# GpSimd's judging of a group between the halves of its last search step, and two pieces of TensorE's work in another order around the flags

## The chip, the cores and the metric

The kernel runs on one core of a Trainium2 chip. The metric is the device time of one execution in microseconds; three executions of the kernel before are shown, with their median.

## The reference, cut to what matters

One layer of cross attention with a top-k selection, and behind it a feed-forward layer with eight experts:

```
x: 4 x 256 x 128, ctx: 4 x 1601 x 128, 16 heads of 8
Q, K, V = norm(x) Wq + bq, ctx Wk + bk, ctx Wv + bv
scores  = Q K / sqrt(8)                        # per batch and head 256 x 1601
keep the 800 highest of the 1601 in each row, softmax over them, times V
x = x + (heads) Wo + bo
y = norm(x); expert = argmax(y Wr); inter = gelu(y W1[expert] + b1[expert])
out = x + norm_affine(inter Wf + bf + y)
```

There are 4 x 16 x 256 rows of 1601 scores. In each the exact threshold of the 800 highest has to be found, and this search is most of the work.

## The kernel before, in words

A tile is 128 rows of scores of one head (128 x 1601); a group is four tiles, two heads with two halves of the 256 rows; there are NG = 32 groups, B = 4 batches. The five engines each run an order of work that is written out by hand; they meet through semaphores alone. The main loop has one step for each s from 3 to 31, and at any time four groups are under way. In step s:

- TensorE computes the scores of group s (`scores(s, k)`, line 1158, four pieces of at most 512 columns into PSUM) and, for group s − 3, the transposed scores with the masks added to them (`weights`, called by `exps`, lines 1104 and 1107), the value products (`values_of(g, h)`, line 1122, one per half of a group), the sum over partitions of the parts (`add_parts`, line 1131) and the flags (`marks(g)`, lines 1142 and 1144: how many rows of the group have failed, as four counts and a sum).
- VectorE evicts each tile of scores (`evict(s, k)`, line 1740). For group s − 2 it copies what lies at or below a reach (`select(g, k)`, line 1541), takes the eight highest of each of seven segments (`candidates(k)`, line 1547), and `order(g)` finds from these the threshold of each row (lines 1555 to 1579). For group s − 3 it reads the flags (`fetch`, line 1745), repairs rows that failed (`verify`), and writes the threshold of tiles 1 to 3 for ScalarE (`cuts`, line 1775) and a mask of tile 0 (`mask`, line 1770).
- ScalarE counts for group s − 1, in three rounds of four tiles, how many scores lie above a trial value (`count(g, r, k)`, line 841), and for group s − 3 makes the masks of tiles 1 to 3 (line 864), the exponentials (line 854), and copies out of PSUM (`copy_parts`, line 873, `heads_out`, line 879).
- GpSimd computes, from each count, the next trial value: `first_step` (line 606), `after_first` with `weigh` (lines 592 to 611, with a power in line 596), `second_step` (lines 625 to 634), `third_step` (lines 642 to 648, which writes the reach that `select` waits for). `highest(g)` (lines 583 to 588) prepares the row maxima that SP sends through memory as `tops`. `judge(g)` (lines 655 to 668, eleven short instructions) decides from the thresholds of `order(g)` which rows have failed; it waits for `order(g)` and TensorE's `marks(g)` waits for it.
- SP starts all transfers: keys and queries of the coming heads (lines 438 and 439) and `tops` (lines 444 and 450).

Around the change the order is this. GpSimd: `third_step(g, 0)`, `third_step(g, 1)`, `highest(g)`, `judge(g - 1)`, and then the first step of the next group. Each of the two halves of `third_step` waits for two tiles of ScalarE's third round. TensorE, at the turn from one step to the next: the last exponent pieces, `add_parts`, `scores(s + 1, 0)`; then `marks(s - 3)`, `values_of(s - 4, 1)`, `exps(s - 3, 0, 3)`, `add_parts(s - 4, 1)`, `scores(s, 1)`. ScalarE's `copy_parts(s - 4, 1)` waits for these value products, and stands ahead of `mask(s - 3, 1)` and `count(s - 1, 1, 0)`. VectorE: `select(s - 2, 0)`, `candidates(0)`, `fetch(s - 3)`, `select(s - 2, 2)`, `verify(s - 3)`, `cuts`, `mask(s - 3, 0)`, `evict(s, 0)`, `candidates(2)`, `select(s - 2, 1)`, `evict(s, 1)`, and, after the other tiles, `order(s - 2)` and `evict(s, 3)`.

Of the kernel before, what the change touches and what calls it, by code (L numbers as in the profile page):

```python
# [37 lines left out]
NG = B * H * QT // G  # L38
# [31 lines left out]
def build(nc, x, ctx, ctxT, WqT, bq, WkT, bk, WvT, bv, WoT, bo, WrT, W1, b1, Wf, bf, gamma, beta,  # L70
          ident_in, blocks_in, heads_in, ranks_in, firsts_in, adds_in, picks_in, out):
    with ExitStack() as es:
# [338 lines left out]
        def col(t, n=1):  # L411
            return slice(t, t + n)
# [151 lines left out]
        def _(pool):  # L564
# [36 lines left out]
            def first_step(g, h):  # L601

                pool.wait_ge(s_cnt[0], G * g + (h + 1) * QT)
                for j in range(QT):
                    t = g * G + h * QT + j
                    pool.tensor_scalar(trial[:, col(t)], sgn[0][:, col(t)], nunit[:, col(t)], base[:, col(t)],  # L606
                                       ALU.mult, ALU.add).then_inc(s_thr[1], 1)

            def after_first(g):

                pool.tensor_scalar(f_off[:], sgn[0][:, col(g * G, G)], -1.0, AIMED, ALU.mult, ALU.add)
                pool.drain()  # L612
                weigh(f_off[:])
# [24 lines left out]
            def third_step(g, h):  # L638

                pool.wait_ge(s_cnt[2], G * g + (h + 1) * QT)  # L640
                c, q = col(g * G + h * QT, QT), col(h * QT, QT)
                pool.tensor_scalar(f_up[:, q], sgn[0][:, c], -STRETCH, 2 * STRETCH * (LEAST - TOPK + NK / 2), ALU.mult, ALU.add)  # L642
                pool.drain()  # L643
                pool.tensor_scalar(f_up[:, q], f_up[:, q], 0.0, None, ALU.max)
                pool.drain()  # L645
                for j in range(QT):
                    t, k = g * G + h * QT + j, h * QT + j
                    pool.tensor_scalar(reach[:, col(g % 2 * G + k)], f_up[:, col(k)], unit[:, col(t)], trial[:, col(t)],  # L648
                                       ALU.mult, ALU.add).then_inc(s_thr[3], 1)

            def judge(g):

                pool.wait_ge(s_top, g + 1)
                t4 = thr[:, col(g * G, G)]
                pool.tensor_tensor(early[:], low[:], trial[:, col(g * G, G)], ALU.subtract)
                pool.tensor_tensor(full[:], seg8[:], t4, ALU.subtract)
                pool.tensor_tensor(tied[:], nxt[:], t4, ALU.subtract)
                pool.tensor_scalar(found[:], t4, 0.0, None, ALU.is_gt)
                pool.drain()
                pool.tensor_scalar(early[:], early[:], 0.0, None, ALU.is_lt)  # L660
                pool.tensor_scalar(full[:], full[:], 0.0, -LOST, ALU.is_lt, ALU.mult)
                pool.tensor_scalar(tied[:], tied[:], 0.0, LOST, ALU.is_equal, ALU.add)
                pool.drain()
                pool.tensor_tensor(early[:], early[:], found[:], ALU.mult)
                pool.drain()
                pool.tensor_tensor(early[:], early[:], full[:], ALU.mult)
                pool.drain()
                pool.tensor_tensor(bad[:], early[:], tied[:], ALU.add).then_inc(s_badr, 1)  # L668
# [39 lines left out]
            def query_parts(b):  # L708

                pool.wait_ge(s_qf, b + 1)  # L710
                if b >= 2:
                    pool.wait_ge(s_pout[SET[b]], stored(b - 1 if b == 3 else b - 2))
                q, (q0, q1, q2), r = qf[SET[b]], qp[SET[b]], qres[SET[b]]
                pool.tensor_copy(q0, q)
                pool.drain()
                pool.tensor_tensor(r, q, q0, ALU.subtract)
                pool.drain()
                pool.tensor_copy(q1, r)
                pool.drain()
                pool.tensor_tensor(q2, r, q1, ALU.subtract).then_inc(s_qp, 1)  # L720

            def key_remainder(b):

                pool.wait_ge(s_k1, b + 1)
                pool.tensor_tensor(kp[SET[b]][2], kres[b], kp[SET[b]][1], ALU.subtract).then_inc(s_kp, 1)

            def search_starts(b):

                pool.wait_ge(s_sg, b + 1)
                c = bass.ds(b * H * QT, H * QT)  # L730
                by_t = lambda arr: arr[:, c].rearrange("p (h t) -> p t h", t=QT)
                s = sig[SET[b]]
                pool.tensor_scalar(by_t(unit), s, SLOPE, None, ALU.mult)
                pool.tensor_scalar(by_t(nunit), s, -SLOPE * STEP0, None, ALU.mult)
                pool.tensor_scalar(by_t(base), s, SHIFT + SLOPE * STEP0 * AIMED, None, ALU.mult)
                pool.tensor_scalar(by_t(trial), s, SHIFT, None, ALU.mult)
                pool.tensor_scalar(by_t(shift), s, SHIFT, None, ALU.mult)
                pool.drain().then_inc(s_st0, 1)
# [4 lines left out]
            for s in range(1, NG):  # L743
                g = s - 1
                first_step(g, 0)
                first_step(g, 1)
                if 1 <= g <= 2:
                    key_remainder(g + 1)
                    search_starts(g + 1)
                after_first(g)  # L750
                if g == 0:
                    search_starts(1)
                second_step(g, 0)
                if g == 0:
                    key_remainder(1)
                second_step(g, 1)
                if g <= 1:
                    query_parts(g + 2)
                third_step(g, 0)
                third_step(g, 1)  # L760
                highest(g)
                if g >= 1:
                    judge(g - 1)

            g = NG - 1
            first_step(g, 0)
# [241 lines left out]
        def _(pe):  # L1008
# [102 lines left out]
            def values_of(g, h):  # L1111

                n = g * 2 + h
                pe.wait_ge(s_exp, (n + 1) * XN)
                if n >= 1:
                    pe.wait_ge(s_ao, n)
                else:
                    pe.wait_ge(s_pz, 1)
                for c in range(KC):
                    m = P if c < KC - 1 else KR  # L1120
                    at = c % 4 * 32
                    mm = pe.matmul(ps_parts[at:at + VD, :], V_all[0:m, c, n * VD:n * VD + VD], PT[h][0:m, c, :],  # L1122
                                   start=(c < 4), stop=(c >= KC - 4))
                mm.then_inc(s_av, 1)
# [10 lines left out]
            def marks(g):  # L1135

                pe.wait_ge(s_badr, g + 1)
                if g == 0:
                    pe.wait_ge(s_kr, B)
                if g >= 1:  # L1140
                    pe.wait_ge(s_exp, emptied(g * 2 * XN))
                pe.matmul(ps_bad(g)[:, 0:G], ones[:], bad[:], start=True, stop=True)  # L1142
                for k in range(G):
                    mm = pe.matmul(ps_bad(g)[:, G:G + 1], ones[:], bad[:, k:k + 1], start=(k == 0), stop=(k == G - 1))
                mm.then_inc(s_badc, 1)

            def scores(s, k):
                t = s * G + k
                n = s * 2 + k // QT
                if k % QT == 0:  # L1150
                    pe.wait_ge(s_stk, 96 * (n + 1))
                if t >= 1:
                    pe.wait_ge(s_ev, t)
                else:
                    pe.wait_ge(s_kr, 1)
                for a in range(0, NK, 512):
                    m = min(512, NK - a)
                    mm = pe.matmul(psf[:, a:a + m], qst[0:3 * PART, n % HR, k % QT * P:k % QT * P + P],  # L1158
                                   kst[0:3 * PART, n % HR, a:a + m], start=True, stop=True)
                mm.then_inc(s_sc, 1)  # L1160
# [102 lines left out]
            def exps(g, first, last):  # L1263
                for i in range(first, last):
                    weights(g, i)
# [54 lines left out]
            variance(3)  # L1320
            keys(3)
            scores(2, 3)
            scores(3, 0)

            for s in range(3, NG):
                marks(s - 3)
                if s >= 4:
                    values_of(s - 4, 1)
                exps(s - 3, 0, 3)
                if s >= 4:  # L1330
                    add_parts(s - 4, 1)
                scores(s, 1)
                exps(s - 3, 3, 6)
                scores(s, 2)
                exps(s - 3, 6, 12)
                values_of(s - 3, 0)
                scores(s, 3)
                exps(s - 3, 12, 14)
                add_parts(s - 3, 0)
                if s + 1 < NG:  # L1340
                    scores(s + 1, 0)

            g = NG - 1
            marks(g - 2)
# [617 lines left out]
```

## Time and profile before

| | us |
|---|---|
| three executions | 1346.28, 1356.32, 1356.86; median 1356.32 |
| the profiled execution | 1350.09, of which span 1348.2 |
| busy in the span | PE 886.7, DVE 1068.1, ACT 1018.8, POOL 560.6 |
| mean granted TensorE clock | 0.646 of full speed |

The page names the engines PE (TensorE), DVE (VectorE), ACT (ScalarE), POOL (GpSimd) and SP. The main loop lies between about 150 and 1170 us of the span; ahead of it stand the projections of the four batches, behind it the last groups and the experts. A line number is that of the kernel before. In a timeline the first column is the start in us of the span, the second the time from the start of the first to the end of the last instruction of the line.

### The profile page before, as it was taken

The numbers are of one execution on the slowest core, as the hardware profiler recorded it, in microseconds if no ns is written. First come the engines' busy times: TensorE is split into PE (matmuls) and PEld (weight loads), VectorE is DVE, ScalarE is ACT, GpSimd is POOL, SyncE is SP. The second block draws the span as 40 slices with busy tenths as digits, with TensorE's granted clock in tenths as the row PEclk, the third lists the DMA queues.
The fourth block names the chain that finished last, engine by engine and source line by source line (L and its number), as shares of the span: only waits on it lengthen the run. The fifth ranks groups of instructions, "written<-read, shape, count | busy, mean of one in ns | idle before, by whom it ended". The sixth has DMA issues, their size and how long they took to land.

```text
span 1348.2 us, 21251 instructions
## 1 busy us (share of the span) xinstructions
PE 886.7 (66%) x6008; PEld 557.3 (41%) x6008; DVE 1068.1 (79%) x3227; ACT 1018.8 (76%) x1484; POOL 560.6 (42%) x1540
## 2 busy tenths in 40 slices
PE   6764466676666666667666666666666566586897
PEld 5542233343333343334433433334333333354576
DVE  4577788888888888888888888888888888978223
ACT  1563688888888889998888888888888888861410
POOL 3342444444444444444444444444444444454102
PEclk8677566656666666665666565656666666566899
DMA  5352111111111111111111011111111111210000
GB/s 174 103 155 39 46 17 17 13 13 18 17 17 17 17 18 17 17 17 17 17 17 17 10 17 18 17 15 12 17 18 17 17 18 17 65 18 9 7 1 16
DMA packets 74046, 37.35 MB, mean 28 GB/s; under 512 B 44661, under 2 KB 67242, under 8 KB 73906
## 3 DMA queue, kind: packets, MB, share of 16 engines
q1 hardware_dynamic: 73906, 35.81, 14.0%
q8 instruction: 48, 0.79, 0.3%
q14 instruction: 92, 0.75, 0.2%
HBM read 27.92 MB, written 7.87 MB: 27 GB/s over the span
## 4 chain that ended last, share of the span: by engine, by line
issue 48%; POOLq 20%; POOL 19%; PE 7%; DVE 3%; ACT 1%; DMA 1%; DVEq 1%; SPq 0%; ACTq 0%
POOL trial L606 8%; POOLq L585 4%; PE ps L1236 3%; POOLq L597 2%; POOLq L643 2%; POOL reach L648 2%; POOLq L636 2%; POOL trial L634 1%; POOL gain L619 1%; POOLq L645 1%; POOLq L631 1%; POOLq L626 1%; POOLq L629 1%; PE ps L1060 1%; POOLq L612 1%
## 5 line engine op out<-in xcount | busy, mean ns | idle before, releaser
L841 ACT ACTIVATE signs<-arena,trial 128x1601 int8<-128x1601 f32 x384 | 624.9, 1633 | 15.3 <-DVE arena L1740 13.8
L1104 PE MATMUL ps<-qst,kst 74*128 74x256 bf16 (+1 forms) x832 | 307.5, 378 | 144.5 <-ACT drop L864 117.5
L1107 PE MATMUL ps<-ident_b,drop 128*128 128x128 bf16 (+1 forms) x1664 | 311.6, 289 | 0.0
L1547 DVE MAX8 cand<-y 128x8 f32<-128x228 f32 (+1 forms) x896 | 279.8, 383 | 11.9 <-issue 0.9
L1740 DVE TENSOR_SCALAR_CACHE_REDUCE arena<-ps,shift 128x1601 f32<-128x1601 f32 x128 | 241.1, 1883 | 39.4 <-PE ps L1158 31.7
L854 ACT ACTIVATE arena<-ps 128x512 f32<-128x512 f32 (+1 forms) x448 | 224.9, 569 | 44.7 <-PE ps L1107 44.5
L1541 DVE SCALAR_TENSOR_TENSOR y<-arena,reach 128x1601 f32<-128x1601 f32 x128 | 241.3, 1885 | 4.6
L1107 PEld LDWEIGHTS ps<-ident_b,drop 128*128 128x128 bf16 (+1 forms) x1664 | 224.5, 135 | 42.9
L1158 PE MATMUL ps<-kst,qst 72*128 72x512 bf16 (+1 forms) x512 | 169.0, 475 | 61.8 <-DVE arena L1740 47.4
L1104 PEld LDWEIGHTS ps<-qst,kst 74*128 74x128 bf16 (+1 forms) x832 | 110.8, 133 | 203.9 <-issue 110.5
L1122 PE MATMUL ps<-arena,V_all 128*9 128x256 f32 (+1 forms) x1664 | 190.5, 543 | 0.0
L864 ACT ACTIVATE drop<-arena,cut 128x1601 bf16<-128x1601 f32 x87 | 138.8, 1637 | 10.7 <-DMA k_parts<-arena 10.7
L625 POOL TENSOR_SCALAR f_at<-sgn 128x2 f32<-128x2 f32 x64 | 12.4, 193 | 294.0 <-ACT signs L841 293.3
L606 POOL TENSOR_SCALAR trial<-sgn,nunit,base 128x1 f32<-128x1 f32 x128 | 118.6, 943 | 27.8 <-ACT signs L841 27.8
L873 ACT ACTIVATE parts<-ps 128x256 f32<-128x256 f32 x64 | 25.2, 394 | 135.6 <-PE ps L1122 135.6
L1158 PEld LDWEIGHTS ps<-kst,qst 72*128 72x128 bf16 x512 | 60.2, 134 | 139.4 <-issue 80.0
L1142 PE MATMUL ps<-bad,ones 128*1 128x4 f32 x64 | 6.2, 167 | 144.4 <-POOL bad L668 143.8
L642 POOL TENSOR_SCALAR f_up<-sgn 128x2 f32<-128x2 f32 x64 | 19.8, 309 | 191.4 <-ACT signs L841 191.0
L1122 PEld LDWEIGHTS ps<-arena,V_all 128*9 128x9 f32 (+1 forms) x1664 | 61.7, 114 | 90.2 <-issue 75.9
L1131 PE MATMUL ps<-adds,parts 128*128 128x9 f32 x256 | 48.8, 301 | 54.7 <-ACT parts L873 54.7
L648 POOL TENSOR_SCALAR reach<-f_up,unit,trial 128x1 f32<-128x1 f32 x128 | 75.4, 600 | 11.7 <-issue 11.7
L841 ACT ACTIVATION_READ_ACCUMULATOR signs<-arena,trial 128x1 f32 x384 | 77.1, 201 | 0.0
(217 smaller groups left out, 1160.1 us busy)
## 6 DMA issues: line engine op xcount, KB each, us to landing
kst<-k_parts SPq DMA_DIRECT2D x192, 75.0 KB
k_parts<-arena SPq DMA_DIRECT2D x12, 400.2 KB, 3.3
arena<-in_ctxT SPq DMA_DIRECT2D x4, 800.5 KB, 6.3
arena<-in_ctx SPq DMA_DIRECT2D x4, 768.0 KB
qst<-q_parts SPq DMA_DIRECT2D x192, 12.0 KB
qst<-tops SPq DMA_DIRECT2D x128, 0.5 KB
q_parts<-drop SPq DMA_DIRECT2D x27, 64.0 KB, 1.6
V_all<-in_W SPq DMA_DIRECT2D x1, 1536.0 KB
```

Of the source, the lines that this page charges most:

```text
L606: pool.tensor_scalar(trial[:, col(t)], sgn[0][:, col(t)], nunit[:, col(t)], base[:, col(t)], ALU.mult, ALU.add).then_inc(s_thr[1], 1)
L648: pool.tensor_scalar(reach[:, col(g % 2 * G + k)], f_up[:, col(k)], unit[:, col(t)], trial[:, col(t)], ALU.mult, ALU.add).then_inc(s_thr[3 ...
L841: act.activation(signs[:, k, :], S_at(g, k), ACT.Sign, bias=trial[:, col(t)], scale=-1.0, accum_out=sgn[r % 2][:, col(t)]).then_inc(s_cnt[ ...
L854: act.activation(PT[h][0:m, XC * j:XC * j + n, :], ps_x(x)[0:m, 0:n * L].rearrange("p (c q) -> p c q", c=n), ACT.Exp).then_inc(s_exp, 1)
L864: act.activation(drop[k], S_at(g, k), ACT.Relu, bias=cut[:, col(k - 1)], scale=-STEEP).then_inc(s_mska, 1)
L1104: pe.matmul(ps_x(x)[0:m, q:q + L], kst[0:3 * PART + 2, n % HR, c * P:c * P + m], qst[0:3 * PART + 2, n % HR, :], start=True, stop=False)
L1107: mm = pe.matmul(ps_x(x)[0:m, q + t * P:q + t * P + P], drop[h * QT + t][:, c * P:c * P + m], ident_b[:], start=False, stop=(t == QT - 1))
L1122: mm = pe.matmul(ps_parts[at:at + VD, :], V_all[0:m, c, n * VD:n * VD + VD], PT[h][0:m, c, :], start=(c < 4), stop=(c >= KC - 4))
L1158: mm = pe.matmul(psf[:, a:a + m], qst[0:3 * PART, n % HR, k % QT * P:k % QT * P + P], kst[0:3 * PART, n % HR, a:a + m], start=True, stop=True)
L1541: dve.scalar_tensor_tensor(y[k % 2][:], sc, reach[:, col(g % 2 * G + k)], sc, ALU.is_le, ALU.mult)
L1547: dve.max(cand[:, k, 8 * i:8 * i + 8], y[k % 2][:, i * SEG:e])
L1740: dve.tensor_scalar(S_at(s, k), psf[:, 0:NK], shift[:, col(t)], None, ALU.add, ALU.max, accum_out=mx[:, s % 3, col(k)]).then_inc(s_ev, 1)
```

## The change: the diff

GpSimd runs `judge(g - 1)` between the two halves of `third_step(g)`, where it stood behind `highest(g)`. TensorE, at the turn of the step, runs `values_of(s - 4, 1)` ahead of `marks(s - 3)`, where it stood behind, and `scores(s, 0)` behind `marks(s - 3)`, where it stood at the end of the step before. No instruction is added or taken away, and no wait inside the functions changes. The parts ahead of and behind the loop keep their order, but for the first `scores(3, 0)`, which moves into the loop.

```
@@ block.gpsimd, for s in range(1, NG), g = s - 1
                 third_step(g, 0)
+                if g >= 1:
+                    judge(g - 1)
                 third_step(g, 1)
                 highest(g)
-                if g >= 1:
-                    judge(g - 1)
@@ block.tensor
             scores(2, 3)
-            scores(3, 0)

             for s in range(3, NG):
-                marks(s - 3)
                 if s >= 4:
                     values_of(s - 4, 1)
+                marks(s - 3)
+                scores(s, 0)
                 exps(s - 3, 0, 3)
...
                 exps(s - 3, 12, 14)
                 add_parts(s - 3, 0)
-                if s + 1 < NG:
-                    scores(s + 1, 0)
```

## Rows read from the trace of the kernel before

**Rows 1.** The chain that ended last: shares of the span by engine.

```profile
issue 48%; POOLq 20%; POOL 19%; PE 7%; DVE 3%; ACT 1%; DMA 1%; DVEq 1%; SPq 0%; ACTq 0%
```

**Rows 2.** Windows: stretch, length, busy PE, PEld, DVE, ACT, POOL, clock, DMA, GB/s.

```profile
571.78:607.65 35.87, 23.55 (x164) 13.99 (x164) 30.74 (x94) 31.26 (x45) 15.84 (x47) 0.60 0.12 16
...
632.00:634.00 2.00, 2.00 (x19) 0.99 (x13) 1.62 (x11) 1.83 (x4) 0.23 (x1) 0.90 0.00 0
```

**Rows 3.** Timeline of TensorE: the flags' first products, first and last of 28.

```profile
181.42 0.19 PE L1142 MATMUL ps<-bad,ones 128*1 128x4 f32 x2 [4.85 <-POOL bad L668]
...
1140.46 0.19 PE L1142 MATMUL ps<-bad,ones 128*1 128x4 f32 x2 [4.43 <-POOL bad L668]
```

**Rows 4.** Waits from 182 to 1141: us in total, times, longest.

```profile
DVE badi L1745 <- PE ps L1144: 64.8, 27, 3.4
DVE arena L1740 <- PE ps L1158: 23.0, 22, 1.3
...
ACT parts L873 <- PE ps L1122: 110.3, 27, 4.5
```

**Rows 5.** Timeline of GpSimd in one step: start, us, [idle before <- releaser].

```profile
600.87 0.19 POOL L642 TENSOR_SCALAR f_up<-sgn 128x2 f32<-128x2 f32 x1 [4.28 <-ACT signs L841]
...
602.23 1.84 POOL L583 TENSOR_SCALAR nmax<-mx 128x4 f32<-128x4 f32 x1
...
604.86 0.20 POOL L655 TENSOR_TENSOR early<-low,trial 128x4 f32<-128x4 f32 x1
...
607.39 0.20 POOL L668 TENSOR_TENSOR bad<-early,tied 128x4 f32<-128x4 f32 x1
607.58 3.86 POOL L606 TENSOR_SCALAR trial<-sgn,nunit,base 128x1 f32<-128x1 f32 x4
...
612.88 1.04 POOL L596 TENSOR_TENSOR i_off<-i_off,c_neg 128x4 f32<-128x4 f32 x1 [0.15 <-issue]
```

**Rows 6.** Timeline of TensorE and ScalarE in the same step.

```profile
607.90 3.57 PE L1122 MATMUL ps<-arena,V_all 128*9 128x256 f32 x23
...
611.51 0.38 ACT L873 ACTIVATE parts<-ps 128x256 f32<-128x256 f32 x1 [4.14 <-PE ps L1122]
...
611.79 1.62 ACT L864 ACTIVATE drop<-arena,cut 128x1601 bf16<-128x1601 f32 x1
...
616.89 1.50 PE L1158 MATMUL ps<-kst,qst 72*128 72x512 bf16 x4
```

**Rows 7.** Timeline of VectorE in the same step.

```profile
600.29 1.88 DVE L1740 TENSOR_SCALAR_CACHE_REDUCE arena<-ps,shift 128x1601 f32<-128x1601 f32 x1 [0.21 <-issue]
...
602.10 1.88 DVE L1541 SCALAR_TENSOR_TENSOR y<-arena,reach 128x1601 f32<-128x1601 f32 x1
604.06 2.19 DVE L1547 MAX8 cand<-y 128x8 f32<-128x228 f32 x7
608.08 0.15 DVE L1745 CAST badi<-ps 1x5 int32<-1x5 f32 x1 [1.83 <-PE ps L1144]
...
610.18 1.05 DVE L1770 TENSOR_SCALAR drop<-arena,thr 128x1601 bf16<-128x1601 f32 x1
...
615.36 1.87 DVE L1541 SCALAR_TENSOR_TENSOR y<-arena,reach 128x1601 f32<-128x1601 f32 x1
```

**Rows 8.** GpSimd's trials of line 606: ns min/median/max, first and last start.

```profile
L606 POOL TENSOR_SCALAR trial<-sgn,nunit,base x128: 337/346/2031, 48.4 to 1180.1; 128x1 f32<-128x1 f32 x128
```

**Rows 9.** Timeline of SP's queue: tops, then the next keys.

```profile
606.37 7.45 SPq L450 DMA_DIRECT2D qst<-tops  x4
622.74 0.30 SPq L438 DMA_DIRECT2D kst<-k_parts  x1
```

**Rows 10.** Timeline ahead of the loop: the last key remainder, and VectorE's first mask.

```profile
140.51 3.01 POOL L725 TENSOR_TENSOR arena<-arena 128x1601 bf16<-128x1601 f32 x1
...
149.00 1.06 DVE L1770 TENSOR_SCALAR drop<-arena,thr 128x1601 bf16<-128x1601 f32 x1 [8.90 <-DMA k_parts<-arena]
```

**Rows 11.** Timeline behind the loop: the select that took longest.

```profile
1216.68 2.28 DVE L1541 SCALAR_TENSOR_TENSOR y<-arena,reach 128x1601 f32<-128x1601 f32 x1
```

More of the change, by code:

```diff
@@ L759, in _ @@
                 third_step(g, 0)
+                if g >= 1:
+                    judge(g - 1)
                 third_step(g, 1)
                 highest(g)
-                if g >= 1:
-                    judge(g - 1)
             g = NG - 1
@@ L1322, in _ @@
             scores(2, 3)
-            scores(3, 0)
             for s in range(3, NG):
-                marks(s - 3)
                 if s >= 4:
                     values_of(s - 4, 1)
+                marks(s - 3)
+                scores(s, 0)
                 exps(s - 3, 0, 3)
@@ L1339, in _ @@
                 add_parts(s - 3, 0)
-                if s + 1 < NG:
-                    scores(s + 1, 0)
             g = NG - 1
```

## The prediction

> **What bounds the kernel now.** I read the chain that ended last first: GpSimd's own instructions and its queue hold 39% of it and "issue" 48%, although GpSimd works less than half of the time [rows 1]. So a slow engine with short instructions sits on the path. Next the busy time of one step: of 35.87 us VectorE works 30.74, ScalarE 31.26, TensorE 23.55 and GpSimd 15.84 [rows 2]. Two engines are nearly full, none is quite. The flags' products give the step: from the one at 181.42 to the one at 1140.46 there are 27 steps, 959.04 us, 35.52 each [rows 3]. What each full engine waited for in that stretch stands in the view of waits: VectorE 64.8 us in 27 times for the flags (L1745) and 23.0 us in 22 times for first products of a score (L1740); ScalarE 110.3 us for the value products (L873) [rows 4]. VectorE without these two waits would need (959.04 − 64.8 − 23.0) / 27 = 32.27 us a step, ScalarE without its wait (959.04 − 110.3) / 27 = 31.4.
>
> Now one step, with the clock at zero where VectorE starts the last eviction of a slot, 600.29. GpSimd waits for ScalarE's last count, starts the second half of third_step at +0.6, highest at +1.9, judge at +4.6, the last instruction of judge ends at +7.3, and only then come the trials of first_step [rows 5]. TensorE stands at the flags, with the value products queued behind them: they run from 607.90 for 3.57 us, and ScalarE, idle for 4.14 us, gets its copy at 611.51, then mask, then count [rows 6]. VectorE could read the flags at +5.96, when candidates(0) ends (604.06 + 2.19), and reads them at +7.79 [rows 7]. So judge, 2.7 us long, is in the path of three engines.
>
> **The change, part by part.** *judge between the halves.* No instruction is added. judge(g−1) needs the result of order, which ends where my clock starts; GpSimd is idle there, as the first half of third_step is over some 4 us before. judge is 2.73 us (604.86 to 607.59). The first 1.8 us run beside the eviction; then VectorE's select(0) starts (602.10, +1.81, to +3.7) [rows 7]. An instruction of GpSimd that meets a select is held: nmax takes 1.84 us when it starts 0.13 us behind this one [rows 5], against 0.34 us for a free trial and 2.03 for one that was held [rows 8]. So the other 0.9 us come behind +3.7 and judge ends at +4.6. From there 0.49 us to the flag read, as now (607.59 to 608.08): +5.1, before VectorE asks at +5.96. The wait of 2.4 us a step goes, all of it.
>
> What is moved behind judge: third_step's second half, 1.36 us (600.87 to 602.23), now +4.6 to +6.0, with slot 2's reach at about +5.7. VectorE's select(2) asks for it at +6.2, so 0.5 us of cover is left; gone, select waits. highest then starts at +6.0 and runs into select(2), +6.2 to +8.1, and into mask, +8.1 to +9.1. The four trials that lie beside these two today take 3.86 us instead of 4 × 0.34 [rows 5, 8], so mask holds GpSimd as well. highest (2.63 us, of which 1.6 held) therefore ends at about +9.9 at the latest and the first trial comes at +10.0 to +10.3, where today it came at +7.6. Its reader is ScalarE's first count behind mask. Mask can start at +8.1 and takes 1.6 [rows 6], so the count waits 0.3 to 0.6 us. ScalarE's 31.4 becomes at most 32.0, still under VectorE's 32.27: I cost it at nothing, and the cover is that 0.3 us.
>
> highest also writes tops later, by 4 to 5 us, and SP, which spends 7.45 us from 606.37 on the transfers out of tops, is done with them at about +18 instead of +13.5. The keys of the next slots are queued on SP behind them; they start at 622.74, +22.4, as they wait for TensorE to leave the old ones [rows 9]. Nobody reads the new tops within the step. Nothing, and the cover is 2 us or more.
>
> *Values ahead of flags.* values_of needs ScalarE's heads copy at about +0.8 and 3.6 us, so it ends at +4.4, ahead of judge. ScalarE is counting until 607.4 and finds its input ready: its 4.1 us wait ends, and it now waits for cuts, which follow the flag read by 2.0 us. If ScalarE runs late by over 1 us, the values, and not judge, would set the flags; the cover up to +5.96 is 1 us.
>
> *First scores of a slot behind the flags.* 1.5 us on TensorE, now from +5.6 to +7.1. Their reader, evict(s,0), comes behind mask, at +9.1. Two us of cover; nothing.
>
> *The second score.* From ScalarE's copy ahead of mask to the end of these products 6.9 us pass (611.51 to 616.89 + 1.50), 6.6 from mask on [rows 6]. VectorE comes to this eviction 7.0 us behind its own mask (610.18 to 615.36 + 1.87), which follows cuts at once [rows 7]. With mask no longer late, the products are 0.4 us early: the 23.0 us go too, though with little cover.
>
> *Once, ahead of the loop.* judge(0) waits for order(0), and third_step(1) and highest(1) now stand behind it, 2.4 us, in front of key_remainder(3) (140.51), whose result is on its way through memory until VectorE's mask starts at 149.00 [rows 10]. Where GpSimd has idle time before key_remainder the loss is nothing, where it has none 2.4 us; I take the middle, 1.2.
>
> *The sum.* VectorE's 32.27 and 0.13 for small covers that sometimes fail give 32.4 us: 27 × 3.12 = 84.2. The step ahead of the 27 has a flag wait too; I take the mean, 2.4. The tail, with its own order of work, I count at nothing. Minus 1.2: 85.4 us. Against the profiled execution, 1350.1 (span 1348.2 and 1.9 around it), that is 1265. The median, 1356.3, is 6.2 above that execution, which gives 1271. The runs shown spread over 10.6 us, two of three near the top: I say 1268.
>
> **A rule that speaks against it.** VectorE's long instructions hold GpSimd; the reverse is seen once: a select that starts just behind a cast of GpSimd takes 2.28 us, not 1.88 [rows 7, 11]. In the loop no select is long. The changed order brings weigh's power, 1.04 us [rows 5], to about +12.8, and select(1) starts at +13.2. By the reverse hold this would cost VectorE up to 1.0 us a step, 27 us in all, and the sum would give 1295 in place of 1268. The Trainium skill says in SBUF — State Buffer, section Who interferes with whom, that whichever of the two issues first keeps the shared pair for its whole instruction. By that rule, the hold would fall on VectorE here; our loop shows only the other side.
>
> **Rivals.**
> *The wait moves to GpSimd's queue (1295).* Either the power holds select(1), or first_step slips behind one more instruction and ScalarE's 31.4 grows past 32.3. One us a step leaves 2.1 of 3.1, 1268 + 27 = 1295. For it: covers of 0.2 to 0.5 us, and GpSimd on 39% of the chain. Against it: a slip has to exceed the cover each step. 0.18.
>
> *judge does not get ahead (1345).* If candidates held GpSimd as select does, judge would end at 5.96 + 0.9 = +6.9 and the flags come at +7.4 instead of +7.79: 0.4 × 27 = 11 us. Against it: judge's instructions beside candidates (604.06 to 606.25) start on time today, 2.73 us for eleven of them. 0.07.
>
> *TensorE loses its fast stretches (1396), the slower side.* Granted clock is 0.60 in the step, that is mostly 1.2 GHz; 0.90 at 632 to 634, where the long run of products, with the value products of the first half and the last score, closes a slot [rows 2]. The change cuts TensorE's work in other places. If all ran at 0.50, 23.55 us would be 23.55 × 0.60 / 0.50 = 28.3, 4.7 more. All of it in the chain: 32.3 + 4.7 = 37.0, 1.5 over today's step, 27 × 1.5 = +40. It decides where over 3.2 of the 4.7 land on the path. Against it: the stretch that is fast is not touched, and the one before the flags has work put together, not apart. 0.09.
>
> **How the numbers follow.** Forecast 0.66, between 1254 (every wait named gone, 64.8 + 23.0 + 2.4 = 90, from a low run as 1346, and 2 us of slack) and 1284. With the first rival, up to 1303, that is 0.84, and a little less at its ends: the range is 1254 to 1303. A measurement here can tell about 1%, 13.6 us, from no change. Faster 0.66 + 0.18 = 0.84, same 0.07, slower 0.09.
>
> **What would show it.** Right: the flag read of VectorE without idle time ahead of it; the wait for a score's second products under 5 us in the loop; ScalarE's value wait gone; flags 32.2 to 32.6 us apart; judge cut in two by a select, so that it takes 4.6 us. Wrong: VectorE waiting at select(2) for reach, ScalarE at its first trial for over 0.7 us, a select of 2 us or more, or TensorE at 0.50 at the end of the slot.

## The result, and the profile after

The changed kernel takes 1254.11 us, median of four runs (1252.45 to 1255.86), against 1354.13 of the kernel before in the same measurement: a ratio of 0.927, interval 0.9227 to 0.9313. The profiled execution's span is 1251.8 us, 96.4 less than before. Line numbers from 1342 on are two lower in the changed kernel.

The first view is the chain that ended last. GpSimd and its queue still hold 41% of it; the chain alone does not say that the bound has moved.

```profile
issue 45%; POOLq 24%; POOL 17%; PE 8%; DVE 4%; ACT 1%; DVEq 1%; DMA 0%; SPq 0%; ACTq 0%
```

The timeline of VectorE's flag reads says it, with the first and the last of the loop's 28. There is no idle time in brackets any more, where [rows 7] has 1.83 us, and the 27 steps between them take 866.89 us, 32.11 each, where [rows 3] gives 959.04 and 35.52.

```profile
175.80 0.13 DVE L1743 CAST badi<-ps 1x5 int32<-1x5 f32 x1
...
1042.69 0.13 DVE L1743 CAST badi<-ps 1x5 int32<-1x5 f32 x1
```

The window of one step (columns as in [rows 2]): the same work in 32.35 us, with VectorE at 30.56 and ScalarE at 31.62 of it.

```profile
593.29:625.64 32.35, 21.76 (x164) 13.79 (x164) 30.56 (x96) 31.62 (x46) 15.19 (x46) 0.68 0.12 18
```

Waits from 176 to 1056 us (total, times, longest), VectorE's longest, then ScalarE's two. Both lines of VectorE in [rows 4] are gone; what is left are short gaps that no other engine ends. ScalarE's 110.3 us for the value products became 14.2 us for cuts.

```profile
DVE arena L1738 <- issue: 6.1, 27, 0.6
...
ACT drop L864 <- DVE cut L1773: 14.2, 24, 0.9
ACT arena L854 <- PE ps L1107: 8.4, 31, 0.4
```

One step of VectorE, with the clock of the prediction at zero at 619.77: select(0) at +1.81, the flags at +5.87, select(2) at +6.08, mask at +7.95.

```profile
619.77 1.88 DVE L1738 TENSOR_SCALAR_CACHE_REDUCE arena<-ps,shift 128x1601 f32<-128x1601 f32 x1 [0.21 <-issue]
621.58 1.89 DVE L1539 SCALAR_TENSOR_TENSOR y<-arena,reach 128x1601 f32<-128x1601 f32 x1
623.54 2.19 DVE L1545 MAX8 cand<-y 128x8 f32<-128x228 f32 x7
625.64 0.13 DVE L1743 CAST badi<-ps 1x5 int32<-1x5 f32 x1
625.85 1.89 DVE L1539 SCALAR_TENSOR_TENSOR y<-arena,reach 128x1601 f32<-128x1601 f32 x1
627.65 0.17 DVE L1773 TENSOR_SCALAR cut<-thr 128x3 f32<-128x3 f32 x1
627.72 1.07 DVE L1768 TENSOR_SCALAR drop<-arena,thr 128x1601 bf16<-128x1601 f32 x1
```

GpSimd in the same step. One instruction of judge is held by select(0) (1.66 us for 0.20) and judge ends at 623.86, +4.1; the second half of third_step ends at 625.36, +5.6; one instruction of highest is held by select(2), and the first trial by mask, to 628.92, +9.15.

```profile
621.52 0.20 POOL L664 TENSOR_TENSOR early<-early,found 128x4 f32<-128x4 f32 x1
621.86 1.66 POOL L666 TENSOR_TENSOR early<-early,full 128x4 f32<-128x4 f32 x1
623.66 0.20 POOL L668 TENSOR_TENSOR bad<-early,tied 128x4 f32<-128x4 f32 x1
623.95 0.19 POOL L642 TENSOR_SCALAR f_up<-sgn 128x2 f32<-128x2 f32 x1
...
624.69 0.67 POOL L648 TENSOR_SCALAR reach<-f_up,unit,trial 128x1 f32<-128x1 f32 x2 [0.17 <-issue]
...
626.18 1.61 POOL L588 TENSOR_TENSOR top_hl<-top_w,top_hl 128x4 bf16<-128x4 f32 x1
627.77 1.15 POOL L606 TENSOR_SCALAR trial<-sgn,nunit,base 128x1 f32<-128x1 f32 x1
```

### The profile page after: what moved, and what is told of

It is laid out like the page before. It is cut to its first block, busy times and chain, and to the rows that moved or that the text cites. A ratio compares the mean times of both kernels' runs of the same rounds, so it can differ in the third digit from the quotient of the medians.

```text
span 1251.8 us, 21251 instructions
## 1 busy us (share of the span) xinstructions
PE 881.1 (70%) x6008; PEld 568.2 (45%) x6008; DVE 1063.5 (85%) x3227; ACT 1021.0 (82%) x1484; POOL 546.1 (44%) x1540
## 4 chain that ended last, share of the span: by engine, by line
issue 45%; POOLq 24%; POOL 17%; PE 8%; DVE 4%; ACT 1%; DVEq 1%; DMA 0%; SPq 0%; ACTq 0%
POOLq L667 4%; POOL top_hl L588 3%; POOL trial L606 3%; PE ps L1236 3%; POOLq L597 3%; POOLq L612 2%; POOL reach L648 2%; POOLq L636 2%; POOL trial L634 2%; POOLq L631 1%; POOL gain L619 1%; POOLq L643 1%; POOLq L626 1%; POOLq L585 1%; POOLq L645 1%
## 5 line engine op out<-in xcount | busy, mean ns | idle before, releaser
L1104 PE MATMUL ps<-qst,kst 74*128 74x256 bf16 (+1 forms) x832 | 317.5, 387 | 192.9 <-ACT drop L864 175.8
L1107 PE MATMUL ps<-ident_b,drop 128*128 128x128 bf16 (+1 forms) x1664 | 321.3, 295 | 0.0
L1107 PEld LDWEIGHTS ps<-ident_b,drop 128*128 128x128 bf16 (+1 forms) x1664 | 230.4, 138 | 45.2
L1122 PE MATMUL ps<-arena,V_all 128*9 128x256 f32 (+1 forms) x1664 | 176.4, 511 | 31.8 <-ACT heads_q L879 31.8
L1158 PE MATMUL ps<-kst,qst 72*128 72x512 bf16 (+1 forms) x512 | 164.5, 464 | 5.4 <-DVE arena L1738 5.4
L864 ACT ACTIVATE drop<-arena,cut 128x1601 bf16<-128x1601 f32 x87 | 138.7, 1632 | 25.5 <-DVE cut L1773 14.2
L1131 PEld LDWEIGHTS ps<-adds,parts 128*128 128x128 f32 x256 | 47.3, 258 | 62.3 <-ACT parts L873 62.3
L606 POOL TENSOR_SCALAR trial<-sgn,nunit,base 128x1 f32<-128x1 f32 x128 | 65.3, 527 | 23.3 <-ACT signs L841 23.3
L655 POOL TENSOR_TENSOR early<-low,trial 128x4 f32<-128x4 f32 x32 | 6.4, 200 | 146.9 <-DVEq L1577 146.9
L1236 PE MATMUL ps<-arena,V_all 128*128 128x256 f32 x256 | 65.9, 413 | 0.0
L1553 DVE MAX8 top<-cand 128x8 f32<-128x56 f32 x384 | 55.1, 206 | 7.9 <-issue 0.9
```

What stands on the lines that cost most here:

```text
L864: act.activation(drop[k], S_at(g, k), ACT.Relu, bias=cut[:, col(k - 1)], scale=-STEEP).then_inc(s_mska, 1)
L1104: pe.matmul(ps_x(x)[0:m, q:q + L], kst[0:3 * PART + 2, n % HR, c * P:c * P + m], qst[0:3 * PART + 2, n % HR, :], start=True, stop=False)
L1107: mm = pe.matmul(ps_x(x)[0:m, q + t * P:q + t * P + P], drop[h * QT + t][:, c * P:c * P + m], ident_b[:], start=False, stop=(t == QT - 1))
L1236: mm = pe.matmul(ps_up(h, c), w1_at(e, c), xm[i % 2][:, a * T:(a + 1) * T], start=(e == 0 and c % 2 == 0), stop=False)
```

## The experiments

The traces of all runs, cut at VectorE's flag reads: up to the second, the 27 steps from there to the 29th, and from the last one, the 32nd, to the end of the span; and the time of each run. The stretch between the 29th and the 32nd, 110 to 116 us, has no column. "changed" is the profiled execution of the result.

| run | median us | up to the 2nd flags | 27 steps | one step | last flags to the end |
|---|---|---|---|---|---|
| before | 1354.13 | 181.8 | 959.04 | 35.52 | 92.4 |
| changed | 1254.11 | 175.8 | 866.89 | 32.11 | 97.4 |
| judge_only | 1257.79 | 180.7 | 868.30 | 32.16 | 97.4 |
| tensor_only | 1316.49 | 181.9 | 925.47 | 34.28 | 97.4 |
| scores_stay | 1289.81 | 178.3 | 901.09 | 33.37 | 97.4 |
| changed_again | 1254.10 | 173.8 | 866.81 | 32.10 | 97.4 |
| judge_twice | 1306.16 | 179.8 | 912.24 | 33.79 | 95.2 |
| power_early | 1250.05 | 173.3 | 866.62 | 32.10 | 94.6 |
| judge_after_both | 1283.09 | 178.8 | 899.04 | 33.30 | 95.7 |
| before_again | 1347.43 (one run) | 176.3 | 957.85 | 35.48 | 97.4 |
| no_tie_check | 1233.79 | 176.5 | 851.83 | 31.55 | 92.4 |
| batched_thresholds | 1250.13 | 182.4 | 862.96 | 31.96 | 94.6 |

**judge_only**: one part of the change alone.

```
 (the kernel before)
                 third_step(g, 0)
+                if g >= 1:
+                    judge(g - 1)
                 third_step(g, 1)
                 highest(g)
-                if g >= 1:
-                    judge(g - 1)
```

> Only GpSimd's move of judge; TensorE's order is that of the kernel before (first scores of a slot, flags, value products). My theory: the flags are free at +5.1 of the step, but the value products start behind them and end at about +8.8, so ScalarE's mask starts at +9.2 in place of +8.1, the second scores come at +15.8 where VectorE is ready at +15.0: 0.8 us a step, 32.9 us, 1276 us in all. Rival, that judge is everything and TensorE's order nothing: 32.1 us a step, 1254.

Measured: ratio 0.9292 (0.9248 to 0.9336) beside 0.9281 (0.924 to 0.9322) for the changed kernel in the same measurement, and 32.16 us a step. My theory missed this one: the value products behind the flags cost nothing that the time can tell, and 1.4 us in all in the loop (868.30 against 866.89). Of the loop's 92.15 us judge's move alone gives 90.7. Its timeline of TensorE, ScalarE and VectorE in one step shows why:

```profile
596.85 0.19 PE L1142 MATMUL ps<-bad,ones 128*1 128x4 f32 x2 [0.62 <-POOL bad L668]
...
597.11 3.57 PE L1122 MATMUL ps<-arena,V_all 128*9 128x256 f32 x23
...
604.98 1.50 PE L1158 MATMUL ps<-kst,qst 72*128 72x512 bf16 x4
```

```profile
600.71 0.38 ACT L873 ACTIVATE parts<-ps 128x256 f32<-128x256 f32 x1 [0.56 <-PE ps L1122]
600.99 1.62 ACT L864 ACTIVATE drop<-arena,cut 128x1601 bf16<-128x1601 f32 x1
```

```profile
600.58 0.17 DVE L1775 TENSOR_SCALAR cut<-thr 128x3 f32<-128x3 f32 x1
...
607.63 1.88 DVE L1740 TENSOR_SCALAR_CACHE_REDUCE arena<-ps,shift 128x1601 f32<-128x1601 f32 x1
```

The products end at 600.68, and cuts, which mask needs too, at 600.75. So in this step the copy (0.28 us to the next start) is about all that mask loses, not the 1.1 us of my working; over the loop ScalarE waits 18.0 us in 22 times for the value products, against 14.2 for cuts in the changed kernel. The second scores end at 606.48, 5.5 us behind mask's start and 1.15 ahead of VectorE's eviction. I had 6.6, from a row in which the granted clock was 0.50 (611.79 to 618.39) and TensorE worked 4.83 us; here the clock was 0.78 and it worked 3.72.

**tensor_only**: the changed kernel with judge back behind highest; TensorE's two moves alone.

> Only TensorE's two moves; judge stays behind highest. My theory: VectorE still waits for the flags by about 2 us, and ScalarE, which gets its copy early, waits for cuts instead. From ScalarE's last count over GpSimd's half (1.4), highest (1.0 to 2.6), judge (2.7), flags 0.5, cuts 2.0, mask 1.6 and 23.2 us of ScalarE's own work the circle is 33.6 to 35.0 us: 1295 to 1330. Rival, that TensorE's queue was the whole wait: 1254. Other rival, that TensorE's order gives nothing without judge: 35.5 us a step, 1350.

Measured: ratio 0.9729 (0.9685 to 0.9773), 34.28 us a step, inside the circle's 33.6 to 35.0. Waits of VectorE and ScalarE from 182 to 1105:

```profile
DVE badi L1743 <- PE ps L1144: 56.8, 27, 2.9
...
ACT drop L864 <- DVE cut L1773: 73.6, 27, 3.2
```

VectorE waits for the flags as before, 2.1 us a time, and ScalarE's wait only gets a new name and 36.7 us less. Alone this half gives 33.6 us of the loop's 92; behind judge's move it gives 1.4 (868.30 against 866.89). The two gains are the same microseconds.

**scores_stay**: judge moved, values ahead of flags, the first scores of a slot left where they were.

```
 (the changed kernel)
+            scores(3, 0)
...
                 marks(s - 3)
-                scores(s, 0)
                 exps(s - 3, 0, 3)
...
                 add_parts(s - 3, 0)
+                if s + 1 < NG:
+                    scores(s + 1, 0)
```

> judge moved and value products ahead of the flags, but the first scores of a slot stay at the end of the step, ahead of both. My theory: these scores wait for the eviction that ends at +1.9, then 1.5 us, value products 3.6 us and flags 0.4, all at 1.2 GHz: the flags come at +7.4, VectorE asks at +6.0, 1.4 us of wait a step, 1290 us; if TensorE runs at 2.4 GHz there, +5.4 and no wait, 1254. Rival, that the place of these scores costs nothing: 1254.

Measured: ratio 0.954 (0.9491 to 0.959), 33.37 us a step. TensorE and VectorE in one step, zero at 604.66:

```profile
606.70 1.50 PE L1158 MATMUL ps<-kst,qst 72*128 72x512 bf16 x4 [2.23 <-DVE arena L1740]
608.13 3.58 PE L1122 MATMUL ps<-arena,V_all 128*9 128x256 f32 x26
611.50 0.24 PE L1142 MATMUL ps<-bad,ones 128*1 128x4 f32 x2
```

```profile
611.98 0.15 DVE L1745 CAST badi<-ps 1x5 int32<-1x5 f32 x1 [1.36 <-PE ps L1144]
```

judge was ready long before (at +4.1); the flags stand behind scores that wait for an eviction, and behind value products, on an engine that works in order: +7.3, and VectorE waits 1.36 us. So the values may go ahead of the flags only if the first scores leave; whether the first scores may leave without the values was not tried. Together the two moves do what the flags first (judge_only) does as well.

**judge_twice**: the first ten instructions of judge in a loop of two.

> The changed kernel with the first ten instructions of judge run twice, 2.5 us more on GpSimd between the halves; the values are the same. My theory: in the changed kernel the flags are 1.0 us and slot 2's reach 0.8 us ahead of VectorE, so 2.5 us more make VectorE wait 1.7 us a step, at the flags or at select(2), 33.8 us a step, 1300 us. Rival, that GpSimd, at 44% busy, has room: 1254.

Measured: 33.79 us a step, ratio 0.9672 (0.964 to 0.9705). Waits of VectorE from 182 to 1090:

```profile
DVE badi L1744 <- PE ps L1145: 28.8, 26, 1.4
DVE y L1540 <- POOL reach L648: 15.2, 27, 0.6
```

2.5 us more on GpSimd come back as 28.8 + 15.2 = 44 us of wait on VectorE, 1.63 a step, so the cover, that of slot 2's reach, was about 0.87 us: GpSimd, 44% busy in the changed kernel, has no more room there.

**judge_after_both**: judge behind both halves, ahead of highest.

> The changed kernel with judge behind both halves of third_step and still ahead of highest. My theory: the second half ends at +1.75, judge's first instruction is held by select(0) until +3.7, judge ends at +6.4 and the flags come at +6.9, 1.0 us behind VectorE: 33.1 us a step, 1281 us. Rival, that only highest in front of judge cost time: 1254.

Measured: 33.30 us a step, ratio 0.9494 (0.9469 to 0.9518); VectorE waits 29.0 us in 26 times for the flags, 1.1 each. To be ahead of highest is not enough: the 1.8 us beside the eviction, in which no select holds GpSimd, must be judge's.

**power_early**: in weigh, ahead of the power.

```
+                pool.tensor_tensor(spare[:], i_off[:], c_neg[:], ALU.pow)
+                pool.drain()
+                for _ in range(2):
+                    pool.tensor_tensor(spare[:], f, f, ALU.mult)
+                    pool.drain()
                 pool.tensor_tensor(i_off[:], i_off[:], c_neg[:], ALU.pow)
```

> The changed kernel with one more power and two small products in weigh, into a spare tile, so that the second power begins about 0.1 to 0.3 us ahead of VectorE's select(1). By the rule that whichever of the two issues first keeps the port for its whole instruction, select(1) is held by about 0.8 us a step: 27 x 0.8 = 22 us, 1276 us, and rows of select near 2.7 us. By the side that the loop has shown so far, that only GpSimd is held, the power is stretched instead and the time stays at 1254.

Measured: ratio 0.9261 (0.9235 to 0.9287), 32.10 us a step: nothing. The second power and select(1) of one step, GpSimd's line and then VectorE's:

```profile
597.90 1.01 POOL L602 TENSOR_TENSOR i_off<-i_off,c_neg 128x4 f32<-128x4 f32 x1
```

```profile
597.93 1.87 DVE L1545 SCALAR_TENSOR_TENSOR y<-arena,reach 128x1601 f32<-128x1601 f32 x1
```

In 22 of 28 steps the power starts 0.02 to 0.14 us ahead of select, takes 1.01 us, and select takes 1.87: neither is held. In the other six select starts 0.16 to 0.23 us ahead and the power takes 2.5 us. By the Trainium skill, SBUF — State Buffer, section Who interferes with whom, the shared pair is an exclusive lock, a VectorE instruction with two SBUF inputs contends for it with a GpSimd one that reads SBUF, and whoever issues first keeps it for the whole instruction; this run agrees where VectorE is first, and not where this short GpSimd instruction is. Behind the loop the other side does show: in the changed kernel too a cast of GpSimd (0.60 us from 1116.26) holds the select that starts 0.01 us behind it, which takes 2.27 us, as in [rows 11]. What sets the cast apart from the power is not shown.

**changed_again** and **before_again**: the same two kernels, for the scatter.

> The changed kernel as it is, a second time, for the scatter of the parts ahead of and behind the loop. My theory: the loop's 27 steps take 867 us again (32.1 each); from the last flags of the loop to the end it took 209.1 us against 207.4 before, because TensorE was granted less of its clock there, and this differs from execution to execution by some us. Rival, that the change itself slows the tail: 209 us again.

> The kernel before, a second time, for a second trace. My theory: its 27 steps take 959 us again; the time from the last flags to the end, 92.4 us in the first trace against 97.4 in each of the five others, depends on TensorE's granted clock there and can come out either way. Rival, that the tail of the kernel before is always 5 us shorter: 92.4 again.

Measured: the loop repeats within 0.1 us of 867 and within 1.2 of 959. The last part does not: 92.4 and 97.4 us for the kernel before. In windows of the first 45 us behind the last flags TensorE is busy for 41.5 to 41.7 us in each of six traces, but the granted clock is 0.92 in the first trace before and 0.81 in the second. It gets through 286 products in the first and 262 in the second, and the part takes 92.4 and 97.4 us; with 0.89 (power_early) it takes 94.6, with 0.87 (judge_twice) 95.2, with 0.81 (changed) 97.4. The figure of changed_again's rival, 209 us from the 29th flags on, did come again (209.0), but before_again took 211.4 there and no_tie_check, which has the change, 92.4 at 0.92 in the last part. So that rival falls: the change does not slow the tail. The rival of before_again, 92.4 again, falls too.

```profile
1255.80:1300.80 45.00, 41.57 (x286) 29.93 (x287) 10.59 (x21) 15.53 (x32) 5.89 (x12) 0.92 0.02 5
```

```profile
1154.35:1199.35 45.00, 41.62 (x262) 29.12 (x262) 8.40 (x13) 14.34 (x28) 4.15 (x6) 0.81 0.02 5
```

The first is the kernel before, the second the changed one.

**no_tie_check**: what sets the step now. This kernel leaves out the check for equal scores at the threshold.

```
                 for k in range(G):
                     dve.scalar_tensor_tensor(hit ...)
-                    dve.scalar_tensor_tensor(pick ...)
```

> The changed kernel without VectorE's four instructions of order that find the score next below the threshold (0.16 us each in the row, 0.65 us a step); left out is the check for equal scores at the threshold. My theory: VectorE, which waits for nothing in the changed loop, now sets the step, so it gets shorter until ScalarE does, whose own work is (866.9 - 14.2) / 27 = 31.6 us: 0.5 us a step, 14 us, 1240 us. Rival, that GpSimd's queue or ScalarE sets the step: 1254.

Measured: 31.55 us a step, ratio 0.9126 (0.9103 to 0.9148). 0.65 us less on VectorE give 0.56. Waits of ScalarE from 182 to 1028:

```profile
ACT arena L855 <- PE ps L1108: 8.0, 30, 0.4
ACT drop L865 <- DVE cut L1772: 0.2, 1, 0.2
```

Its wait for cuts is gone: 0.2 us in all are left of the 14.2. The bound of the changed loop was VectorE. 0.56 us further on ScalarE has caught up with it; as VectorE still waits for next to nothing (0.9 us in all, for scores), the two are level, and which of them sets this step is not shown.

**batched_thresholds**: the same eight instructions as five over all four tiles (`same = ranks == rank`, two products, two sums).

> The changed kernel with the last eight instructions of order, one per tile and output, put together as one comparison, two products and two sums over all four tiles; same values. Eight at 0.165 us, 1.3 us, against 0.26 + 0.25 + 0.17 + 0.2 + 0.2 us with two drains: about 0.25 us less a step. My theory (VectorE sets the step): 27 x 0.25 = 7 us less, 1247 us. Rival: 1254.

Measured: ratio 0.924 (0.9217 to 0.9262), 31.96 us a step. The loop is 3.9 us shorter than the changed kernel's, not 7; the medians, 1250.1 and 1254.1, lie in the same direction, but the intervals overlap, so a better kernel is not shown by the time alone.

## Why the prediction came out as it did, step by step

In short: the bound, the two waits of VectorE and the place of judge were right, the term for one step was 0.29 us too long, and the part given to TensorE's order was wrong.

**The bound and the two waits.** This held. VectorE without its waits for the flags and for second scores was to set the step. Both waits went, and no_tie_check shows that VectorE sets it.

**32.4 us a step, where 32.11 came.** This term was mis-sized, and 27 × 0.29 = 8 us of the 14 between 1268 and 1254.1 are its doing; some 3 lie in the ends, below, and 3 in the base, as 1268 was set 3 us above the 1265 that the sum gave from the profiled execution. The 0.13 for covers that fail was not needed, as no cover failed. And the floor was not 32.27: the loop lost 92.15 us, while the two waits held 87.8. The other 4.35 us are where waits stood: in [rows 7] a select or an eviction without a wait starts about 0.08 us before the one ahead of it ends (602.10 against 600.29 + 1.88), and with a wait it cannot; 49 waits at 0.08 us would be 3.9 us. VectorE's busy time, in which overlap counts once, bears this out: over the 27 steps it falls from 830.27 to 825.92 us, by just 4.35, for the same instructions. That 1254.1 lies within the range, 0.1 us above its lower end, is luck: that end allowed for 90 us of named waits, the medians lie 100 apart, and it was low enough only because it was reckoned from the lowest run, 1346.

**judge at +4.6, reach at +5.7, first trial at +10.0 to +10.3.** They came at +4.1, +5.3 for slot 2, and +9.15. The place and the holder were right, the hold too long: I let all of judge's last 0.9 us run behind select(0), but the instruction that was caught ended 0.05 us behind select, and only one of 0.20 us came after. The same with highest: it was held once, by select, and mask's hold fell on the first trial instead. So ScalarE did not wait for a trial at all. judge_twice puts the cover of slot 2's reach at 0.87 us where I had 0.5.

**Values ahead of flags, and the second scores.** This step failed as an explanation. I let ScalarE's 4.1 us end through TensorE's order. judge_only has the old order and the same step: with the flags 3 us earlier the value products come 3 us earlier too, and end just when cuts does. My working behind that, mask 1.1 us late and the scores 0.8 us behind VectorE, took two ends too late (judge's, and that of the second scores, which I reckoned at 1.2 GHz).

**First scores behind the flags, at nothing.** Right for the kernel as changed, with 2 us of cover on paper; what I did not say is that with the values ahead this move is a condition: without it 1.26 us a step come back (scores_stay).

**The power ahead of select(1).** In the changed kernel the case did not arise: the power came at +11.2, not +12.8, and in each step of the loop it ended 0.57 to 0.96 us ahead of select(1). power_early made the case, and there this power held nothing. The first rival had its price from this, and falls with it; its other half, a late first trial, did not come either, as ScalarE waited for none.

**The ends.** Ahead of the loop key_remainder(3) comes 0.8 us later against the last key residue (9.63 against 8.83 us), where I took 1.2. That is far below what this part scatters by itself, 173.3 to 182.4 us over twelve traces. The tail scatters by 5 us with the granted clock. In the traces shown 96.4 = 92.15 in the loop + 6.0 ahead of it − 1.7 behind it. Of the 6.0 about 2.9 is the flag wait of the step before the 27. The 1.7 is 5.0 lost to the clock, less 3.3 won between the 29th and the last flags (114.9 us before, 111.7 changed), where I had counted nothing.

**The other rivals.** judge got ahead, and TensorE did not lose its clock: the granted clock over the 27 steps was 0.61, against 0.60 before.

## What to carry to other kernels

When a short chain of small instructions gates several full engines, put it in the gap where its own inputs become ready and its engine idles; which neighbour it passes matters to a microsecond. Two edits that remove waits on the same circle are not added up: price each alone, and ask what the other still has to give. An engine at 44% can have under one microsecond of room at the place that counts.

## What the runs showed of the hardware

- A GpSimd instruction caught by a VectorE select (two inputs in SBUF) or mask is held until that one ends, and does what is left of its own work behind it: one of 0.20 us took 1.66 and ended 0.05 behind select, a trial of 0.34 took 1.15 and ended 0.13 behind mask, a power of 1.01 took 2.5 and ended 0.86 behind select. Started 0.02 to 0.14 us ahead of the select, the power was not held and held nothing, in 22 steps.
- The granted clock behind the loop was 0.81 to 0.92 over 45 us in which TensorE was busy for the same 41.6 us, and the part took 97.4 to 92.4 us accordingly, with the change and without it.
